# ELU's last step in four of the eight attention units: from one VectorE instruction to a ReLU on ScalarE and two instructions on GpSimd

## The chip, the cores and the metric

The kernel runs on one core of one Trainium2 chip, alone. The metric is the device time of one execution in microseconds (us), as the median of three runs.

## What is computed

Two stages stand one behind the other on four graphs of 512 rows and 512 columns (2048 rows in all). The first is a graph attention network of two layers with 8 heads of 64 columns each; its adjacency is the layer-normed input. The second is a mixture of 16 routed experts and one shared expert, which is two thirds of the time and isn't touched.

```python
def gat_layer(x, adj, W, a_self, a_neigh, b):
    feat = jnp.einsum('nf,hfo->hno', x, W)
    attn_self = jnp.einsum('hno,ho->hn', feat, a_self)
    attn_neigh = jnp.einsum('hno,ho->hn', feat, a_neigh)
    e = jax.nn.leaky_relu(attn_self[:, :, None] + attn_neigh[:, None, :], 0.2)
    e = e + MASK_VAL * (1.0 - adj)[None, :, :]
    alpha = jax.nn.softmax(e, axis=-1)
    out = jnp.einsum('hnm,hmo->hno', alpha, feat) + b[:, None, :]
    out = jnp.transpose(out, (1, 0, 2)).reshape(out.shape[1], -1)
    return jax.nn.elu(out)
...
h = gat_layer(ctx, layernorm(x), W0, ...)
x = x + gat_layer(h, layernorm(x), W1, ...)
x = x + experts(layernorm(x))
```

ELU of v is v where v is positive and exp(v) - 1 where it isn't.

## The kernel before, in words

**Units and rows.** The attention stage is worked off in eight units, one per graph and layer, in the order of a list: `UNITS = ((0, 0), (1, 0), (0, 1), (2, 0), (1, 1), (3, 0), (2, 1), (3, 1))`. The first number is the graph, the second the layer. A unit has 32 rows (8 heads by 4 chunks of 128 rows of the graph), and all units together have 256. Every engine runs its own loop over the row number r, with its instructions written out in an order fixed by hand; they meet only through semaphores.

**What a row passes through.** VectorE makes two rows' leaky values at a time (`slope_step`, L1002) and then the masked score of row r with its extreme value (`score_step`, L1013) into a ring of five places (`RING = 5`). GpSimd turns the score's sign and adds the extreme value (`from_max`, L489). TensorE transposes the row (`transpose_step`, L1382), two rows ahead of the row that it mixes. ScalarE takes the exponential (`exp_step`, L700), and TensorE multiplies it by the features (`mix_step`, L1397). In one turn of its loop TensorE transposes row r + 2, does a piece of the next unit's preparation, and mixes row r. After every fourth row VectorE takes a reciprocal (L1023), for which it waits until row r - 5 is mixed, and ScalarE scales the values out of PSUM (`value_step`, L789).

**ELU.** Two heads are one part p of 128 x 512 values (p = 0 to 31, four to a unit: `p // HP` is the unit). ScalarE makes min(v, 0) and its exponential in row 8p + 12 (`elu_exp_step`, L797 and L799), into the tile `neg`. VectorE ends it in row 8p + 18 (`elu_step`, L1036): one instruction that adds -1 to `neg` and takes the maximum with the value. In layer 0 the result goes to `h_sb` (a part of the tile that the profile calls attention), in layer 1 back into the value's tile (`pos` for even p, `prod` for odd p), and GpSimd adds it to `x_sb` in row 8p + 19 (`add_residual`, L517).

**Who waits for it.** The layer-1 unit of a graph is prepared during the unit ahead of it. For that TensorE transposes the four parts of `h_sb` (`turn_h`, L1414) in rows 1, 3, 5 and 7 of that unit, the k-th of them once part k of the layer-0 unit has its ELU (`elu_done`) and the bank is free: ScalarE copies the transposed part out as a rounded high half (L723), and VectorE takes the low half from the bank (`turned_low`, L1052) six rows later in its own loop, in rows 7, 9, 11 and 13 of the unit. For unit 2 (graph 0, layer 1) the four parts are p = 0 to 3, and the fourth is transposed in row 39.

**GpSimd's other work.** In its loop stand also the masks of graphs 1, 2 and 3, each in six rows (`mask_normalize` L530, `mask_scale` L535), which begin in rows 25, 40 and 104, the bias of the features (L526), two short jobs on the weights (L498, L506), and in the last unit the low halves of the first shared expert's weights (L554). VectorE's score of a unit's first row waits for that graph's mask.

Of the kernel before, what the change touches and what calls it, by code (L numbers as in the profile page):

```python
# [5 lines left out]
def gat_then_experts(nc, x, ctxT, W0, as0, an0, b0, W1, as1, an1, b1, gateT, experts, out):  # L6
# [58 lines left out]
    with ctx:  # L65
# [193 lines left out]
        FEATURES_AT = ((16, 19, 22, 25), (17, 21, 25, 29))  # L259
        EVAC_LAG, BIAS_LAG = 2, 5  # L260

        def down_bank(t):
# [49 lines left out]
        elu_exp = sem("elu_exp")  # L312
        elu_done = sem("elu_done")
        x2_ready = sem("x2_ready")
        moe_set = sem("moe_set")
# [147 lines left out]
        def _(pool):  # L463
# [39 lines left out]
            def w1_low_part(k):  # L503
# [3 lines left out]
                                        ALU.subtract).then_inc(w1_low, 1)  # L507

            def add_residual(p):

# [54 lines left out]
            for r in range(TILES + TAIL):  # L565
# [10 lines left out]
                if r in W1_LOW_AT:  # L576
                    w1_low_part(W1_LOW_AT.index(r))
                if r % 8 == 3 and 0 <= (r - 19) // 8 < TILES // 8:
                    add_residual((r - 19) // 8)
                n = (r - R * (NU - 1) - SPLIT_LOW_AT) // 2  # L580
# [102 lines left out]
        def _(act):  # L683
# [108 lines left out]
            def elu_exp_step(p):  # L792

                if p >= 1:
                    act.wait_ge(elu_done, p)
                act.wait_ge(value_ready, 2 * p + 2)
                nc.scalar.activation(neg[:], (pos, prod)[p % 2][:], ACT.Relu, scale=-1.0).then_inc(min_ready, 1)  # L797
                act.wait_ge(min_ready, p + 1)
                nc.scalar.activation(neg[:], neg[:], ACT.Exp, scale=-1.0).then_inc(elu_exp, 1)  # L799

# [144 lines left out]
        def _(dve):  # L945
# [79 lines left out]
            def elu_step(p):  # L1025

                u, j = p // HP, p % HP
                g, l = UNITS[u]
                dve.wait_ge(elu_exp, p + 1)
                if l == 0:  # L1030
                    if g >= 1:
                        dve.wait_ge(prep_done, first_step[unit_of[g - 1, 1]] + j + 1)
                    out_ = h_sb[:, :, j * P:(j + 1) * P]
                else:
                    out_ = values[p % 2]
                nc.vector.scalar_tensor_tensor(out_, below_zero, -1.0, values[p % 2], ALU.add, ALU.max).then_inc(elu_done, 1)  # L1036

# [65 lines left out]
            for r in range(TILES + TAIL):  # L1103
# [5 lines left out]
                if r % NC == 0 and 0 <= (r - 8) // NC < TILES // NC:  # L1109
                    reciprocal_step((r - 8) // NC)  # L1110
                if r % 8 == 2 and 0 <= (r - 18) // 8 < TILES // 8 - 1:
                    elu_step((r - 18) // 8)
# [43 lines left out]
            second_low(0)  # L1156
            elu_step(TILES // 8 - 1)
            second_low(1)
# [565 lines left out]
```

## Time and profile before

| | |
|---|---|
| median of three runs | 1228.19 us (1227.19 to 1229.21) |
| the profiled execution's own time | 1229.15 us |
| its span, first to last instruction | 1227.5 us |
| attention stage | from about 28 us to about 478 us of the span |
| TensorE busy | 1172.7 us (96%) |
| VectorE busy | 798.2 us (65%) |
| GpSimd busy | 670.3 us (55%) |
| ScalarE busy | 579.2 us (47%) |
| mean granted TensorE clock | 0.988 |

A busy share is an average over both stages. TensorE's ends are modelled, so its busy time says little on how near it is to its limit; what counts for a change in the attention stage is which engine the others wait for there, stretch by stretch. The clock is given as a share of full speed (2.4 GHz): 0.50 is 1.2 GHz.

### The profile page before, as it was taken

The page shows a single profiled execution, that of the slowest core. Times are in us where ns is not written, and L with a number is a line of the kernel's source. Part 1 is how long each engine was busy: PE and PEld are TensorE (multiplying, and loading weights), DVE is VectorE, ACT ScalarE, POOL GpSimd, SP SyncE. Part 2 cuts the span into 40 slices and gives each one's busy share as a digit, 9 for nine tenths or more (in the row PEclk, how much of TensorE's full clock was granted, in tenths as well). Part 3 has the DMA queues.
Part 4 walks back from the last instruction along what each step waited for, and adds up shares of the span by engine and source line. Part 5 has one row for each costly group of instructions (what it writes and reads, how often), then busy time and mean ns, then how long its engine had stood idle before and what let it go on. Part 6 is the DMA issues. An engine that isn't in the chain of part 4 may idle for free.

```text
span 1227.5 us, 26123 instructions
## 1 busy us (share of the span) xinstructions
PE 1172.7 (96%) x7801; PEld 1077.9 (88%) x7802; DVE 798.2 (65%) x1683; ACT 579.2 (47%) x1312; POOL 670.3 (55%) x793
## 2 busy tenths in 40 slices
PE   4989999999999989999999899999999999999996
PEld 1878999898898989999989889999999999998896
DVE  4889799989988796119889245443555454554642
ACT  2567677677667677343333433322333342442431
POOL 3776557556454666345544645544554545555653
PEclk9989999999999989999999999999999999999998
DMA  6311121221221332411111365564565665666553
GB/s 197 107 41 45 36 63 53 82 63 44 75 69 44 107 144 92 161 15 26 18 18 18 85 177 125 118 138 77 150 148 149 146 147 142 149 150 149 135 93 60
DMA packets 50686, 118.35 MB, mean 96 GB/s; under 512 B 10800, under 2 KB 11824, under 8 KB 50608
## 3 DMA queue, kind: packets, MB, share of 16 engines
q0 software_dynamic: 18832, 43.26, 19.8%
q1 hardware_dynamic: 31776, 74.10, 18.5%
q8 instruction: 43, 0.70, 0.2%
q14 instruction: 35, 0.29, 0.1%
HBM read 85.23 MB, written 32.11 MB: 96 GB/s over the span
## 4 chain that ended last, share of the span: by engine, by line
PE 65%; DVE 10%; DMA 8%; issue 8%; POOL 5%; ACT 1%; DVEq 1%; POOLq 0%; SPq 0%; ACTq 0%
PE o_ps L1397 13%; DMA out_rows<-t_sb,sidx 8%; PE tr_ps L1382 7%; PE o_ps L1566 6%; PE o_ps L1567 6%; PE o_ps L1568 6%; PE f_ps L1581 4%; PE f_ps L1583 4%; PE f_ps L1582 4%; DVE attention L1013 3%; PE f_ps L1593 2%; DVE f_ps L1002 2%; PE tr_ps L1566 2%; PE tr_ps L1567 2%; PE tr_ps L1568 2%
## 5 line engine op out<-in xcount | busy, mean ns | idle before, releaser
L489 POOL TENSOR_SCALAR attention<-attention,mx 128x512 f32<-128x512 f32 x256 | 188.5, 739 | 164.7 <-DVE mx L1013 162.5
L1566 PE MATMUL o_ps<-split,xT_hi 128*128 (+1 forms) x720 | 240.9, 335 | 3.1 <-DVE xT_lo L1308 3.1
L1567 PE MATMUL o_ps<-split,xT_hi 128*128 (+1 forms) x720 | 233.0, 324 | 0.0
L1568 PE MATMUL o_ps<-split,xT_lo 128*128 (+1 forms) x720 | 232.0, 322 | 0.0
L637 POOL DMA_INDIRECT out_rows<-t_sb,sidx x72 | 122.2, 1697 | 163.3 <-DVE t_sb L1322 92.1
L700 ACT ACTIVATE attention<-tr_ps 128x512 f32<-128x512 f32 x256 | 152.7, 602 | 111.8 <-PE tr_ps L1382 110.0
L1002 DVE SCALAR_TENSOR_TENSOR f_ps<-f_ps,scol,t_sb 128x512 f32<-128x512 f32 x256 | 180.7, 752 | 9.6 <-ACT f_ps L693 4.8
L1382 PE MATMUL tr_ps<-ident,attention 128*128 128x128 f32 x1024 | 162.5, 283 | 16.3 <-POOL attention L489 12.9
L1304 DVE TENSOR_TENSOR hid<-sg,o_ps 128x352 f32<-128x352 f32 x73 | 37.9, 519 | 185.3 <-ACT sg L847 185.1
L1382 PEld LDWEIGHTS tr_ps<-ident,attention 128*128 128x128 f32 x1024 | 126.1, 159 | 20.4 <-POOL attention L489 19.6
L1397 PEld LDWEIGHTS o_ps<-feat_even,attention 128*128 128x128 f32 x1024 | 132.8, 199 | 10.4 <-issue 8.5
L1566 PEld LDWEIGHTS o_ps<-split,xT_hi 128*128 128x128 f32 x720 | 135.3, 188 | 6.8 <-issue 6.8
L1567 PEld LDWEIGHTS o_ps<-split,xT_hi 128*128 128x128 f32 x720 | 135.6, 188 | 0.0
L1397 PEld LDWEIGHTS o_ps<-attention 128*128 128x128 f32 x1024 | 131.0, 195 | 5.2
L1568 PEld LDWEIGHTS o_ps<-split,xT_lo 128*128 128x128 f32 x720 | 135.4, 188 | 0.0
L1397 PE MATMUL o_ps<-feat_even,attention 128*128 128x65 f32 x1024 | 134.8, 276 | 0.0
L1581 PE MATMUL f_ps<-split,hidT_hi 128*128 (+3 forms) x312 | 130.4, 418 | 3.8 <-POOL hidT_lo L596 3.8
L847 ACT ACTIVATE sg<-o_ps 128x352 f32<-128x352 f32 x73 | 33.9, 464 | 208.0 <-PE o_ps L1568 208.0
L1013 DVE CUSTOM_DVE_ANT_0 attention<-f_ps,attention 128x512 f32<-128x512 f32 x192 | 128.9, 681 | 3.2 <-POOL attention L535 3.1
L1397 PE MATMUL o_ps<-attention 128*128 128x65 f32 x1024 | 130.9, 272 | 0.0
L1583 PE MATMUL f_ps<-split,hidT_lo 128*128 (+3 forms) x312 | 123.8, 397 | 0.0
L1582 PE MATMUL f_ps<-split,hidT_hi 128*128 (+3 forms) x312 | 122.9, 394 | 0.0
(248 smaller groups left out, 2205.1 us busy)
## 6 DMA issues: line engine op xcount, KB each, us to landing
w_stage<-in_experts SPq DMA_DIRECT2D x36, 704.0 KB, 5.8
t_sb<-t_rows SPq DMA_DIRECT2D x64, 256.0 KB, 3.3
w_stage<-in_experts SPq DMA_DIRECT2D x18, 768.0 KB, 7.0
x_sb<-in_x SPq DMA_DIRECT2D x4, 1024.0 KB, 7.1
out_rows<-x_sb SPq DMA_DIRECT2D x4, 1024.0 KB, 5.7
xn_rows<-x_sb SPq DMA_DIRECT2D x4, 1024.0 KB, 4.6
out_rows<-t_sb POOLq DMA_DIRECT2D x16, 256.0 KB, 4.1
out_rows<-t_sb,sidx POOLq DMA_INDIRECT x72, 4.9
```

The source lines that it names most:

```text
L489: nc.gpsimd.tensor_scalar(ring[:, r % RING, :], ring[:, r % RING, :], -1.0, mx[:, r % RING:r % RING + 1], ALU.mult, ALU.add).then_inc(shif ...
L700: nc.scalar.activation(eT[:, r % RING_T, :, :], tr_ps[:, r % 2, :, :], ACT.Exp).then_inc(exp_ready, 1)
L1002: nc.vector.scalar_tensor_tensor(z_ps[:, r % 2, :], t_ps, scol[:, u % 2, c, h:h + 1], t_sb[:, q % 2, :], ALU.add, ALU.min).then_inc(z_read ...
L1013: nc.vector.tensor_tensor_reduce(out=ring[:, slot, :], in0=z_ps[:, r % 2, :], in1=masks[UNITS[u][0]][:, c, :], scale=1.0, scalar=3.0e38, o ...
L1382: last = nc.tensor.transpose(tr_ps[:, r % 2, m, :], ring[:, r % RING, m * P:(m + 1) * P], ident[:])
L1397: last = nc.tensor.matmul(mix_ps(q)[:, c, :], eT[:, r % RING_T, m, :], feats[u % 2][:, m, h, :], start=(m == 0), stop=(m == NC - 1))
L1566: nc.tensor.matmul(bank, xT_hi[:, i, k, :], hi, start=(k == 0), stop=False)
L1567: nc.tensor.matmul(bank, xT_hi[:, i, k, :], lo, start=False, stop=False)
L1568: last = nc.tensor.matmul(bank, xT_lo[:, i, k, :], hi, start=False, stop=(k == KC - 1))
L1581: nc.tensor.matmul(bank, hidT_hi[0:rows, c, :], hi, start=(first and c == 0), stop=False)
L1582: nc.tensor.matmul(bank, hidT_hi[0:rows, c, :], lo, start=False, stop=False)
L1583: last = nc.tensor.matmul(bank, hidT_lo[0:rows, c, :], hi, start=False, stop=(final and c == DC - 1))
```

## The change

`ELU_BY_POOL = (0, 2, 4, 7)` names four units (graph 0 layer 0, graph 0 layer 1, graph 1 layer 1, graph 3 layer 1). For their 16 parts VectorE's instruction is gone. ScalarE takes, between the two instructions that it had, a ReLU of the value in its own place. GpSimd, in row 8p + 19 behind its other work of that row and ahead of `add_residual`, adds -1 to `neg` in its own place, waits for that instruction's own semaphore `elu_less_one`, and adds `neg` and the rectified value. The other 16 parts stay on VectorE. The last part (p = 31), which VectorE did behind its loop, between two pieces of the weights, goes to GpSimd too.

```diff
+        ELU_BY_POOL = (0, 2, 4, 7)
+
+        def elu_out(p):
+
+            u, j = p // HP, p % HP
+            return h_sb[:, :, j * P:(j + 1) * P] if UNITS[u][1] == 0 else values[p % 2]
+
+        def elu_place_free(engine, p):
+
+            u, j = p // HP, p % HP
+            g, l = UNITS[u]
+            if l == 0 and g >= 1:
+                engine.wait_ge(prep_done, first_step[unit_of[g - 1, 1]] + j + 1)
+            if j == 0 and p > 0:
+                engine.wait_ge(elu_done, p)
...
+            def elu_step(p):
+
+                pool.wait_ge(elu_exp, p + 1)
+                elu_place_free(pool, p)
+                nc.gpsimd.tensor_scalar(below_zero, below_zero, -1.0, None, ALU.add).then_inc(elu_less_one, 1)
+                pool.wait_ge(elu_less_one, HP * ELU_BY_POOL.index(p // HP) + p % HP + 1)
+                nc.gpsimd.tensor_tensor(elu_out(p), below_zero, values[p % 2], ALU.add).then_inc(elu_done, 1)
...
                 if r % 8 == 3 and 0 <= (r - 19) // 8 < TILES // 8:
+                    if (r - 19) // 8 // HP in ELU_BY_POOL:
+                        elu_step((r - 19) // 8)
                     add_residual((r - 19) // 8)
...
                 nc.scalar.activation(neg[:], (pos, prod)[p % 2][:], ACT.Relu, scale=-1.0).then_inc(min_ready, 1)
                 act.wait_ge(min_ready, p + 1)
+                if p // HP in ELU_BY_POOL:
+                    nc.scalar.activation((pos, prod)[p % 2][:], (pos, prod)[p % 2][:], ACT.Relu)
                 nc.scalar.activation(neg[:], neg[:], ACT.Exp, scale=-1.0).then_inc(elu_exp, 1)
...
-                if r % 8 == 2 and 0 <= (r - 18) // 8 < TILES // 8 - 1:
+                if r % 8 == 2 and 0 <= (r - 18) // 8 < TILES // 8 and (r - 18) // 8 // HP not in ELU_BY_POOL:
                     elu_step((r - 18) // 8)
...
             second_low(0)
-            elu_step(TILES // 8 - 1)
             second_low(1)
```

On GpSimd, at rows 40 to 45, where the mask of graph 2 is made (tile `w_stage`; each L489 is `from_max` of one row r, the first one here of row 41), the program stood like this before:

```order
L530 TENSOR_SCALAR w_stage<-x_sb,minus_mean,rstd 128x512
L489 TENSOR_SCALAR attention<-attention,mx 128x512
L530 TENSOR_SCALAR w_stage<-x_sb,minus_mean,rstd 128x512
L535 TENSOR_SCALAR w_stage<-w_stage 128x512
L489 TENSOR_SCALAR attention<-attention,mx 128x512
L530 TENSOR_SCALAR w_stage<-x_sb,minus_mean,rstd 128x512
L535 TENSOR_SCALAR w_stage<-w_stage 128x512
L489 TENSOR_SCALAR attention<-attention,mx 128x512
L535 TENSOR_SCALAR w_stage<-w_stage 128x512
```

and stands like this now (line numbers of the changed file: L505 is `from_max`, L554 and L559 are the mask, L529 and L531 the new step):

```order
L554 TENSOR_SCALAR w_stage<-x_sb,minus_mean,rstd 128x512
L505 TENSOR_SCALAR attention<-attention,mx 128x512
L554 TENSOR_SCALAR w_stage<-x_sb,minus_mean,rstd 128x512
L559 TENSOR_SCALAR w_stage<-w_stage 128x512
L505 TENSOR_SCALAR attention<-attention,mx 128x512
L554 TENSOR_SCALAR w_stage<-x_sb,minus_mean,rstd 128x512
L559 TENSOR_SCALAR w_stage<-w_stage 128x512
L529 TENSOR_SCALAR neg<-neg 128x512
L531 TENSOR_TENSOR attention<-neg,prod 128x4x128
L505 TENSOR_SCALAR attention<-attention,mx 128x512
L559 TENSOR_SCALAR w_stage<-w_stage 128x512
```

The ELU of p = 3, which stood on VectorE behind the score of row 42, stands on GpSimd behind `from_max` of rows 42 and 43 and four mask instructions.

On ScalarE, around row 36 (part p = 3), the three lines of ELU stand ahead of the exponential of row 37 (L726) and of the second copied part of `h_sb` (L749, L723 before). Now:

```order
L726 ACTIVATE attention<-tr_ps 128x512
L823 ACTIVATE neg<-prod 128x512
L826 ACTIVATE prod<-prod 128x512
L827 ACTIVATE neg<-neg 128x512
L726 ACTIVATE attention<-tr_ps 128x512
L749 ACTIVATE split<-f_ps 128x512
```

The row L826 is new there, and everything behind it in ScalarE's queue comes after one more instruction.

## Rows read from the trace of the kernel before

**Rows 1.** The page's chain of work that ended last: share of the span by engine.
```profile
PE 65%; DVE 10%; DMA 8%; issue 8%; POOL 5%; ACT 1%; DVEq 1%; POOLq 0%; SPq 0%; ACTq 0%
```
**Rows 2.** Durations of single instructions: ns, least/median/most, first and last start.
```profile
L1036 DVE SCALAR_TENSOR_TENSOR attention<-neg,pos x8: 685/687/690, 60.4 to 362.6; 128x512 f32<-128x512 f32 x8
L489 POOL TENSOR_SCALAR attention<-attention,mx x256: 683/692/1073, 28.2 to 473.5; 128x512 f32<-128x512 f32 x128
L535 POOL TENSOR_SCALAR attention<-attention x8: 613/616/627, 84.5 to 218.5; 128x512 f32<-128x512 f32 x8
L517 POOL TENSOR_TENSOR x_sb<-x_sb,pos x8: 1271/1276/1292, 175.6 to 478.3; 128x512 f32<-128x512 f32 x8
```
**Rows 3.** GpSimd behind a wait on itself (timeline; total of waits); two ScalarE instructions in a row.
```profile
1.31 0.29 POOL L466 TENSOR_SCALAR_AFFINE_SELECT ident<-ident 128x128 f32<-128x128 f32 x1 [0.24 <-POOL ident L464]
...
POOL xg L626 <- POOL gidx L623: 33.9, 38, 1.0
...
442.17 1.07 ACT L700 ACTIVATE attention<-tr_ps 128x512 f32<-128x512 f32 x2
```
**Rows 4.** Timelines of VectorE and GpSimd, rows 22 to 32: start us, us, instruction, [idle before].
```profile
76.33 0.23 DVE L975 RECIPROCAL rstd<-rstd 128x12 f32<-128x12 f32 x1 [0.80 <-ACT rstd L836]
79.97 0.68 DVE L1036 SCALAR_TENSOR_TENSOR attention<-neg,prod 128x512 f32<-128x512 f32 x1
80.14 1.06 POOL L489 TENSOR_SCALAR attention<-attention,mx 128x512 f32<-128x512 f32 x1 [1.34 <-DVE mx L1013]
90.83 0.69 DVE L1013 CUSTOM_DVE_ANT_0 attention<-f_ps,attention 128x512 f32<-128x512 f32 x1 [3.10 <-POOL attention L535]
```
**Rows 5.** Timelines of ScalarE, VectorE, GpSimd and TensorE, rows 37 to 43.
```profile
102.88 0.59 ACT L723 ACTIVATE split<-f_ps 128x512 fp32r<-128x512 f32 x1
103.62 0.68 DVE L1052 TENSOR_TENSOR split<-f_ps,split 128x512 fp32r<-128x512 f32 x1
106.33 1.07 POOL L489 TENSOR_SCALAR attention<-attention,mx 128x512 f32<-128x512 f32 x1 [0.33 <-DVE mx L1013]
110.13 0.61 POOL L535 TENSOR_SCALAR w_stage<-w_stage 128x512 f32<-128x512 f32 x1
108.19 0.63 PE L1414 MATMUL f_ps<-ident,attention 128*128 128x128 f32 x4 [0.55 <-DVE split L1052]
```
**Rows 6.** TensorE's timeline at idle stretches; stretches with granted clock (the figure before the last two).
```profile
72.28 1.09 PE L1382 MATMUL tr_ps<-ident,attention 128*128 128x128 f32 x4 [2.49 <-POOL attention L489]
78.00:79.00 1.00, 1.00 (x4) 0.52 (x3) 1.00 (x3) 0.20 (x1) 0.80 (x2) 0.58 0.00 0
448.46 0.63 PE L1382 MATMUL tr_ps<-ident,attention 128*128 128x128 f32 x4 [1.25 <-ACT attention L700]
452.88 1.11 PE L1382 MATMUL tr_ps<-ident,attention 128*128 128x128 f32 x4 [2.94 <-POOL attention L489]
461.00:463.00 2.00, 2.00 (x20) 2.00 (x19) 2.00 (x5) 1.50 (x3) 1.01 (x2) 0.97 0.00 0
```
**Rows 7.** Timelines of ScalarE and TensorE, rows 101 to 108.
```profile
207.45 0.59 ACT L723 ACTIVATE split<-f_ps 128x512 fp32r<-128x512 f32 x1
217.29 0.66 PE L1382 MATMUL tr_ps<-ident,attention 128*128 128x128 f32 x4 [0.49 <-POOL attention L489]
```
**Rows 8.** Timelines of GpSimd and TensorE, rows 171 and 172.
```profile
319.74 1.28 POOL L517 TENSOR_TENSOR x_sb<-x_sb,prod 128x512 f32<-128x512 f32 x1
323.61 0.60 PE L1382 MATMUL tr_ps<-ident,attention 128*128 128x128 f32 x4
```
**Rows 9.** The chain (first row) and timelines of GpSimd and TensorE, rows 242 to 253.
```profile
446.89 0.60 DVE pos L1036
...
452.79 1.27 POOL L517 TENSOR_TENSOR x_sb<-x_sb,pos 128x512 f32<-128x512 f32 x1
455.39 1.06 PE L1382 MATMUL tr_ps<-ident,attention 128*128 128x128 f32 x4
471.72 0.66 PE L1382 MATMUL tr_ps<-ident,attention 128*128 128x128 f32 x4 [0.30 <-POOL attention L489]
```

More of the change, by code:

```diff
@@ L313, in gat_then_experts @@
         elu_done = sem("elu_done")
+        elu_less_one = sem("elu_less_one")
         x2_ready = sem("x2_ready")
@@ L1025, in elu_step @@
             def elu_step(p):
-                u, j = p // HP, p % HP
-                g, l = UNITS[u]
                 dve.wait_ge(elu_exp, p + 1)
[L1030 to L1036, printed above, removed]
+                elu_place_free(dve, p)
+                nc.vector.scalar_tensor_tensor(elu_out(p), below_zero, -1.0, values[p % 2], ALU.add, ALU.max).then_inc(elu_done, 1)
             def sum_products(n):
```

## The prediction

> **What bounds the kernel now.** First the page's chain of work that ended last: 65% of it is TensorE, VectorE has 10%, GpSimd 5%, ScalarE 1% [rows 1]. For the change only the attention stage counts, so I walked that chain in order of time there, and then read each engine's timeline where the chain leaves TensorE. It does so in five stretches: 28 to 108 us, 196 to 217, 303 to 320, 372 to 378 and 436 to 472. In them VectorE sets the pace, except where the masks or the last weights put GpSimd in front: 80 to 91, 211 to 217 and 465 to 472. Between them TensorE works without a gap, so a delay of TensorE at the end of one stretch is never made up.
>
> The instruction that VectorE loses takes 0.69 us [rows 2], and 0.60 of the chain [rows 9]. Of its 32 runs eight lie on that chain, and seven of these belong to the four units (at 60.5, 94.1, 106.2, 198.7, 305.7, 317.8 and 446.9 us).
>
> **The price of the pieces.** The new instruction with -1 in place is like the mask's L535 (0.62), the addition like L517 (1.28) [rows 2]. Between them GpSimd waits for its own semaphore: nearest is L466 with 0.24 us, far above lies the wait of a gather for its index copy, 33.9 us over 38, so 0.9 [rows 3]; nothing at all is the lower end. I take 0.24, as there too a plain instruction follows one. The step then costs GpSimd 0.62 + 0.24 + 1.28 = 2.14, less an overlap of 0.04 with the next: **2.1 us** (1.9 to 2.8), for 0.60 on VectorE.
>
> GpSimd gets something back. `from_max` takes 0.69, but 1.06 when VectorE's ELU instruction runs beside it (79.97 and 80.14 us) [rows 2, 4]. Without that one, 0.37 is gained once per part, where GpSimd is behind.
>
> The Trainium skill, SBUF — State Buffer, section "Who interferes with whom", says why: a VectorE instruction with two SBUF inputs and a GpSimd instruction that reads SBUF hold each other off, for the whole of an instruction. By that rule `from_max` would have waited until 80.65 and 0.51 would come back each time, which makes the sum 0.4 us smaller; the row shows 0.37.
>
> A page speaks against the change: the Trainium skill, GPSIMD Engine Reference, section "Engine selection", gives two-input elementwise work to VectorE, since GpSimd is about 2x slower there and about even with one input. The trace has 1.28 against 0.69, a factor of 1.86. With the page's factor an addition would be 1.38, and the sum 0.4 us larger.
>
> The ReLU on ScalarE is one more 128x512 instruction; two such take 1.07 together [rows 3], so one more adds between 0.47 (1.07 less one alone at 0.60) and 0.54; I take 0.52. It holds back all that stands behind it in ScalarE's queue.
>
> **Place A, rows 26 to 43.** (1) VectorE is 0.60 earlier from 60.5 us, but at 76.33 it waits 0.80 for ScalarE [rows 4], whose queue now holds the ReLU of p = 1 (+0.52): 0.1 is left. (2) At 80.14 GpSimd begins an unbroken stretch with the mask of graph 1, and VectorE waits 3.10 for its end [rows 4]. The step of p = 1 stands inside: -0.1 - 0.37 + 2.1 = +1.6 at 90.83. (3) The ELU of p = 2 is gone from VectorE: +1.0. (4) ScalarE's second copy of `h_sb` ended at 102.88 + 0.59 = 103.47, and VectorE's low half began at 103.62 [rows 5]; with +1.0 and the ReLU of p = 3 ahead the copy ends at 105.02, so VectorE is at +1.4. (5) `from_max` of row 42 starts at 106.33 + 1.4. From there on GpSimd doesn't wait: mask of row 43 ends at 110.13 + 0.61 + 1.4 - 0.37 = 111.8, and the step of p = 3 at 113.9. (6) TensorE's fourth transposition of `h_sb` needs that part. It ran at 108.19 after 0.55 us of idle time [rows 5], and now runs at 114.0: **+5.8 us**. TensorE's work ahead of it ends at about 107.6 + 1.4 = 109.0, so it idles about 5 us.
>
> **The clock.** An idle stretch of 2.49 us and one of 2.94 are followed by matmuls at half clock (1.2 GHz; 1.09 and 1.11 for four transpositions, against 0.60), one of 1.25 is not. After them TensorE works from 72.28 to about 78.8 and from 452.88 to about 461.1 before it is at 2.4 GHz again [rows 6]. Half of 6.6 and of 8.2 us is lost, 3.3 to 4.1; I take 3.7. In A idle time is longer than in either, and TensorE is the bound behind it, so **+3.7**. A: 9.5.
>
> **Place B, rows 98 to 108.** VectorE gains 0.60 at 198.7, but the ReLU of p = 11 makes ScalarE's copy end at 207.45 + 0.59 + 0.52 = 208.56 [rows 7], where VectorE's low half began at 208.19: +0.4 there. From row 106 GpSimd is in front with the mask of graph 3, with + 0.4 - 0.37 + 2.1 ahead of its residual sum. TensorE's transposition at 217.29 waited for it [rows 7] and comes **2.1** later. It was idle for 0.5 to 0.7 before it (the ends are modelled), 0.2 of VectorE's gain brings TensorE there sooner, and the idle time becomes about 3.0. That is above both idle times that the clock didn't survive, so **+3.7** again. B: 5.8.
>
> **Place C, rows 162 to 172.** The same loss of VectorE's gain behind ScalarE. GpSimd has no mask here: its residual sum moves from 319.74 to about 321.6, `from_max` of row 172 ends at 323.5, and TensorE wanted it at 323.61 [rows 8]: **0**.
>
> **Place D, rows 242 to 253.** VectorE is 0.60 earlier from 446.81. The step of p = 28 then keeps GpSimd: its residual sum starts at 452.79 - 0.6 + 2.1 = 454.3, `from_max` of row 244 ends at 456.3, for a transposition that began at 455.39 (0.2 of that start is overlap) [rows 9]: +0.7. The rest of the stretch carries it on; from 465 us GpSimd is in front, with -0.37 and the step of p = 29: TensorE's start at 471.72 [rows 9] comes 0.7 - 0.37 + 2.1 = **+2.4** later.
>
> The twelve parts not named have their step where GpSimd or VectorE has slack; p = 30 and 31 run beside the first experts' matmuls. What hides them is VectorE's wait for TensorE's mixing; were it gone, each would cost up to 2.1 less 0.60.
>
> **Sum.** 5.8 + 3.7 + 2.1 + 3.7 + 0 + 2.4 = 17.7. The profiled execution took 1229.15, so 1246.9; it stands 0.96 above the median of 1228.19, which gives **1245.9 us**.
>
> **The rivals.**
> - Only A drops the clock. B's idle time is near those that did it, and it is the difference of two small numbers. 17.7 - 3.7: 1242.2. Chance 0.2.
> - The clock falls once more, at D (idle about 2 us ahead of row 252) or between rows 27 and 28, where GpSimd's step adds idle time. Or GpSimd's own wait is 0.9, five times 0.7 more. 17.7 + 3.7: 1249.6. Chance 0.26.
> - No idle stretch costs clock: 10.3, so 1238.5. Only A's length speaks against it, and strongly. Chance 0.08.
> - Faster: the step is hidden. GpSimd is only 55% busy, and VectorE's seven instructions leave the chain, 7 x 0.60 = 4.2: 1224.0. The point from which this decides is place A: GpSimd must end the step of p = 3 before 108.2, when `from_max` and the mask alone keep it until 110.74 [rows 5]. Chance 0.05.
> - The change doesn't show: gains of 4.2 and losses cancel within 0.2% (about 2.5 us, what a measurement of this kernel can tell from none), say if TensorE reached its fourth transposition late for another reason. Chance 0.04.
>
> **How the numbers follow.** The forecast has 0.37, the rivals the rest. From 1237 (no clock lost, the step at 1.9 instead of 2.1, which takes off 1) to 1252 (the clock lost once more and the step 0.5 dearer at five places) lie the first three rivals and the forecast. Faster by over 0.2% has 0.05, within it 0.04, slower 0.91.
>
> **What would show it.** TensorE waits some 5 us for GpSimd's new addition ahead of its fourth transposition of `h_sb` in row 39, then has a granted clock of 0.50 for 6 to 8 us; the attention stage ends some 18 us later; VectorE waits about 1.6 us longer for the mask of graph 1; `from_max` with 1.06 is gone in the four units; the experts' part keeps its length. Wrong would make it: GpSimd's two instructions well under 2.1 together, or a clock that stays up over 5 idle us, or TensorE making up for delays between the stretches, which this trace doesn't show.

## The result, and the profile after

| | before | changed |
|---|---|---|
| median | 1228.7 us (1227.19 to 1238.42, 4 runs) | 1263.51 us (1255.68 to 1267.92, 4 runs) |
| ratio to before, 95% interval | | 1.0278 (1.0252 to 1.0305) |
| the profiled execution | 1229.15 us, span 1227.5 | 1264.36 us, span 1262.7 |
| mean granted TensorE clock | 0.988 | 0.968 |

The change costs 34 us. The forecast had 17.7 us and a range that ended at 1252: the sign and the first wait were right, the size was not. (Ratios are formed within rounds, so they can differ a little from the quotient of two medians.)

From the page of the changed kernel: the span, busy time by engine, the granted clock in 40 slices, the chain that ended last, and two groups of instructions (busy, mean ns | idle before, releaser).

```profile
span 1262.7 us, 26159 instructions
PE 1190.8 (94%) x7801; PEld 1094.6 (87%) x7802; DVE 789.3 (63%) x1667; ACT 587.9 (47%) x1328; POOL 703.4 (56%) x825
PEclk9887998899999997999999999999999999999999
PE 72%; DVE 8%; POOL 7%; issue 5%; ACT 3%; DMA 3%; DVEq 1%; POOLq 0%; ACTq 0%; SPq 0%
L505 POOL TENSOR_SCALAR attention<-attention,mx 128x512 f32<-128x512 f32 x256 | 183.2, 720 | 160.6 <-DVE mx L1041 159.3
L1402 PE MATMUL tr_ps<-ident,attention 128*128 128x128 f32 x1024 | 169.3, 292 | 29.1 <-POOL attention L505 23.3
```

VectorE has 9 us less to do (798.2 before), GpSimd 33 us more (670.3 before). TensorE does the same work and is busy 18 us longer (1172.7 before), at a lower clock. On the chain, VectorE lost 2 points and GpSimd gained 2 against [rows 1]; TensorE gained 7.

The first surprise is in the durations. Single instructions of the changed kernel (ns, least/median/most, first and last start): GpSimd's -1, its addition, ScalarE's new ReLU, `from_max` and the mask.

```profile
L529 POOL TENSOR_SCALAR neg<-neg x16: 1487/1490/1524, 59.9 to 517.8; 128x512 f32<-128x512 f32 x16
L531 POOL TENSOR_TENSOR attention<-neg,prod x2: 1259/1264/1269, 83.1 to 115.7; 128x512 f32<-128x512 f32 x2
L826 ACT ACTIVATE pos<-pos x8: 629/630/632, 51.7 to 503.2; 128x512 f32<-128x512 f32 x8
L505 POOL TENSOR_SCALAR attention<-attention,mx x256: 685/692/1070, 27.7 to 505.1; 128x512 f32<-128x512 f32 x128
L559 POOL TENSOR_SCALAR attention<-attention x8: 617/618/627, 80.9 to 240.1; 128x512 f32<-128x512 f32 x8
```

L529 takes 1.49 us each of its 16 times, where the forecast took the mask's 0.62 [rows 2]; the mask itself still takes 0.62. The addition is the 1.28 forecast. The whole step is seen on GpSimd's timeline, first p = 0, then p = 3 in row 43 (`from_max`, mask, step):

```profile
59.87 1.52 POOL L529 TENSOR_SCALAR neg<-neg 128x512 f32<-128x512 f32 x1
61.48 1.27 POOL L531 TENSOR_TENSOR attention<-neg,pos 128x512 f32<-128x512 f32 x1
...
110.11 0.69 POOL L505 TENSOR_SCALAR attention<-attention,mx 128x512 f32<-128x512 f32 x1 [1.58 <-DVE mx L1041]
...
113.53 0.62 POOL L559 TENSOR_SCALAR w_stage<-w_stage 128x512 f32<-128x512 f32 x1
114.12 1.49 POOL L529 TENSOR_SCALAR neg<-neg 128x512 f32<-128x512 f32 x1
115.69 1.26 POOL L531 TENSOR_TENSOR attention<-neg,prod 128x512 f32<-128x512 f32 x1
```

From 59.87 to 62.75 the step of p = 0 takes 2.9 us: 1.52, a gap of 0.09, and 1.27; from 114.12 to 116.94, where `from_max` follows, that of p = 3 takes 2.8. The same step of p = 9 stands in row 91, with the residual sum behind it:

```profile
203.81 1.50 POOL L529 TENSOR_SCALAR neg<-neg 128x512 f32<-128x512 f32 x1
205.39 1.27 POOL L531 TENSOR_TENSOR prod<-neg,prod 128x512 f32<-128x512 f32 x1
206.74 1.27 POOL L541 TENSOR_TENSOR x_sb<-x_sb,prod 128x512 f32<-128x512 f32 x1
```

Against before, TensorE and VectorE now wait like this:

```profile
78.40 0.63 PE L1402 MATMUL tr_ps<-ident,attention 128*128 128x128 f32 x4 [1.19 <-ACT attention L726]
85.08 0.66 PE L1402 MATMUL tr_ps<-ident,attention 128*128 128x128 f32 x4 [1.40 <-POOL attention L505]
87.09 1.12 PE L1402 MATMUL tr_ps<-ident,attention 128*128 128x128 f32 x4 [0.52 <-POOL attention L505]
90.06 0.69 DVE L1041 CUSTOM_DVE_ANT_0 attention<-f_ps,attention 128x512 f32<-128x512 f32 x1 [5.10 <-POOL attention L559]
117.00 1.11 PE L1434 MATMUL f_ps<-ident,attention 128*128 128x128 f32 x4 [5.57 <-POOL attention L531]
208.73 0.66 PE L1402 MATMUL tr_ps<-ident,attention 128*128 128x128 f32 x4 [1.44 <-POOL attention L505]
210.52 1.06 PE L1402 MATMUL tr_ps<-ident,attention 128*128 128x128 f32 x4
238.93 1.11 PE L1402 MATMUL tr_ps<-ident,attention 128*128 128x128 f32 x4 [3.65 <-POOL attention L505]
479.48 1.12 PE L1402 MATMUL tr_ps<-ident,attention 128*128 128x128 f32 x4 [2.57 <-POOL attention L505]
501.38 0.66 PE L1402 MATMUL tr_ps<-ident,attention 128*128 128x128 f32 x4 [2.09 <-POOL attention L505]
```

The wait for the addition ahead of the fourth transposition of `h_sb` is there at 117.00, with the 5 us foretold. Others are not in the forecast's sum: 1.19 at 78.40, with the first stretch below beginning at 80 us, 1.40 and 0.52 ahead of the transpositions of rows 28 and 29 (85 to 87 us), 1.44 at 208.73, 2.09 ahead of row 252. Behind the last three, four transpositions take 1.06 to 1.12, at once or one turn later. Stretches of the changed kernel, with the busy time of TensorE, its weight loads, VectorE, ScalarE and GpSimd, and then the granted clock:

```profile
79.00:84.00 5.00, 4.68 (x23) 3.50 (x21) 4.03 (x12) 2.94 (x9) 4.92 (x6) 0.66 0.19 57
86.00:101.00 15.00, 14.48 (x77) 14.35 (x76) 7.27 (x19) 6.85 (x15) 11.24 (x15) 0.54 0.06 17
114.00:128.00 14.00, 11.00 (x54) 10.84 (x55) 5.97 (x14) 4.98 (x12) 7.47 (x10) 0.51 0.07 20
209.00:217.00 8.00, 8.00 (x47) 8.00 (x45) 4.04 (x12) 3.83 (x7) 5.14 (x8) 0.57 0.10 29
236.00:244.00 8.00, 5.08 (x21) 3.97 (x22) 4.04 (x10) 3.51 (x9) 6.67 (x9) 0.57 0.46 166
479.00:493.00 14.00, 11.41 (x55) 11.22 (x56) 10.94 (x25) 6.60 (x15) 12.30 (x13) 0.51 0.07 20
503.00:510.00 7.00, 6.71 (x33) 6.72 (x34) 0.18 (x1) 3.13 (x6) 7.00 (x8) 0.51 0.00 0
```

An eighth stretch, of 6.8 us, lies at 55 to 63 us. Added up from windows of 1 us between 0 and 560 us, TensorE was at 1.2 GHz for 71.7 us in the changed kernel's profiled execution, and for 17.1 us in that of before (72 to 79 and 450 to 462 us). These sums leave out the start: ahead of about 45 us the windows of before show 1.00, though four transpositions took 1.05 us there. Where TensorE is the bound, half of such a stretch is lost: up to 27 us for the 54.6 more.

**Where the time went, by place.** ScalarE's scaling of the values (L789 before, L815 after) marks every fourth row. Its start in row 47, before and then changed:

```profile
120.43 0.93 ACT L789 ACTIVATE prod<-o_ps,rec 128x64 f32<-128x64 f32 x4
```

```profile
134.33 0.52 ACT L815 ACTIVATE prod<-o_ps,rec 128x64 f32<-128x64 f32 x2
```

From 120.43 to 134.33, the changed kernel is 13.9 us late there. The same difference for all 64 of them gives this table (the last column is an experiment below):

| place | forecast | changed | `less_one_two_ops` |
|---|---|---|---|
| start, to row 7 | 0 | -4.2 | -3.8 |
| A, rows 8 to 47 | 9.5 | 18.1 | 12.1 |
| rows 48 to 95 | 0 | 4.9 | 0.8 |
| B, rows 96 to 111 | 5.8 | 5.1 | 3.6 |
| rows 112 to 183, with C | 0 | 3.1 | 0.8 |
| rows 184 to 255, with D | 2.4 | 7.8 | 2.9 |
| behind row 255 | 0 | 0.5 | -2.1 |
| span | 17.7 | 35.2 | 14.2 |

The start is nothing of the change: the first stretch at half clock ended earlier in this execution. A transposition at 36.68 took 0.61 us in the changed kernel; in before they took 1.05 until 43.78. It varies from run to run by some 4 us.

### The profile page after: what moved, and what is told of

Its sections match the earlier page's. It is cut to its first block, busy times and chain, and to the rows that moved or that the text cites. A ratio compares the mean times of both kernels' runs of the same rounds, so it can differ in the third digit from the quotient of the medians.

```text
span 1262.7 us, 26159 instructions
## 1 busy us (share of the span) xinstructions
PE 1190.8 (94%) x7801; PEld 1094.6 (87%) x7802; DVE 789.3 (63%) x1667; ACT 587.9 (47%) x1328; POOL 703.4 (56%) x825
## 3 DMA queue, kind: packets, MB, share of 16 engines
q1 hardware_dynamic: 31776, 74.10, 17.7%
## 4 chain that ended last, share of the span: by engine, by line
PE 72%; DVE 8%; POOL 7%; issue 5%; ACT 3%; DMA 3%; DVEq 1%; POOLq 0%; ACTq 0%; SPq 0%
PE o_ps L1417 13%; PE o_ps L1586 7%; PE o_ps L1587 7%; PE o_ps L1588 7%; PE tr_ps L1402 7%; PE f_ps L1601 5%; PE f_ps L1603 5%; PE f_ps L1602 5%; DMA out_rows<-t_sb,sidx 2%; PE f_ps L1613 2%; PE tr_ps L1573 2%; DVE attention L1041 2%; PE tr_ps L1586 1%; PE tr_ps L1587 1%; PE tr_ps L1588 1%
## 5 line engine op out<-in xcount | busy, mean ns | idle before, releaser
L505 POOL TENSOR_SCALAR attention<-attention,mx 128x512 f32<-128x512 f32 x256 | 183.2, 720 | 160.6 <-DVE mx L1041 159.3
L726 ACT ACTIVATE attention<-tr_ps 128x512 f32<-128x512 f32 x256 | 152.6, 601 | 138.6 <-PE tr_ps L1402 137.4
L1402 PE MATMUL tr_ps<-ident,attention 128*128 128x128 f32 x1024 | 169.3, 292 | 29.1 <-POOL attention L505 23.3
L1030 DVE SCALAR_TENSOR_TENSOR f_ps<-f_ps,scol,t_sb 128x512 f32<-128x512 f32 x256 | 180.8, 752 | 13.2 <-ACT f_ps L719 7.1
L1402 PEld LDWEIGHTS tr_ps<-ident,attention 128*128 128x128 f32 x1024 | 131.1, 164 | 34.1 <-POOL attention L505 32.4
L1417 PEld LDWEIGHTS o_ps<-feat_even,attention 128*128 128x128 f32 x1024 | 135.9, 203 | 11.0 <-issue 8.6
L1417 PEld LDWEIGHTS o_ps<-attention 128*128 128x128 f32 x1024 | 138.1, 204 | 5.2
L1417 PE MATMUL o_ps<-feat_even,attention 128*128 128x65 f32 x1024 | 137.7, 280 | 0.0
L1417 PE MATMUL o_ps<-attention 128*128 128x65 f32 x1024 | 137.4, 280 | 0.0
```

The lines of the kernel that those rows point to most:

```text
L505: nc.gpsimd.tensor_scalar(ring[:, r % RING, :], ring[:, r % RING, :], -1.0, mx[:, r % RING:r % RING + 1], ALU.mult, ALU.add).then_inc(shif ...
L726: nc.scalar.activation(eT[:, r % RING_T, :, :], tr_ps[:, r % 2, :, :], ACT.Exp).then_inc(exp_ready, 1)
L1030: nc.vector.scalar_tensor_tensor(z_ps[:, r % 2, :], t_ps, scol[:, u % 2, c, h:h + 1], t_sb[:, q % 2, :], ALU.add, ALU.min).then_inc(z_read ...
L1402: last = nc.tensor.transpose(tr_ps[:, r % 2, m, :], ring[:, r % RING, m * P:(m + 1) * P], ident[:])
L1417: last = nc.tensor.matmul(mix_ps(q)[:, c, :], eT[:, r % RING_T, m, :], feats[u % 2][:, m, h, :], start=(m == 0), stop=(m == NC - 1))
```

## The experiments

One theory stood at the beginning: the loss is GpSimd's step, 0.7 us dearer than forecast because of the -1 instruction, in five places where GpSimd is in front, and TensorE's clock multiplies it. Rivals: ScalarE's ReLU holds up more than thought; the place of the step in GpSimd's order (behind the mask) and not its price makes it; a single long wait makes most of it. Each run has its own numbers below. A half-clock time is always counted in the profiled execution, as above.

### The -1 with a second operation

```diff
-nc.gpsimd.tensor_scalar(below_zero, below_zero, -1.0, None, ALU.add)
+nc.gpsimd.tensor_scalar(below_zero, below_zero, -1.0, 1.0, ALU.add, ALU.mult)
```

> The changed kernel, but GpSimd's instruction with -1 is written with two operations (add -1, times 1.0) in place of one; the result is the same. In the changed kernel it took 1.49 us, against 0.62 for the mask's instruction, which has two. Theory 1, form: the one-operation form is what is slow; this one takes 0.6 to 0.7 us, a step costs GpSimd 2.0 instead of 2.8, and the five steps on the path give back 0.85 each, 4 us, and some of the clock with them: 1245 to 1258. Rival, the addition of -1 in place is slow as such (its tile, its value): still 1.5 us and 1263.

Measured: 1246.05 us (1243.37 to 1254.29), ratio 1.017 (1.0128 to 1.0211). The group and the step of p = 3 in its trace, with the transposition that waited for it:

```profile
L529 POOL TENSOR_SCALAR neg<-neg 128x512 f32<-128x512 f32 x16 | 10.0, 625 | 1.8 <-ACT neg L827 1.8
...
108.09 0.63 POOL L529 TENSOR_SCALAR neg<-neg 128x512 f32<-128x512 f32 x1
108.81 1.26 POOL L531 TENSOR_TENSOR attention<-neg,prod 128x512 f32<-128x512 f32 x1
...
110.12 1.12 PE L1434 MATMUL f_ps<-ident,attention 128*128 128x128 f32 x4 [4.72 <-POOL attention L531]
109.00:124.00 15.00, 13.88 (x64) 12.31 (x65) 5.97 (x14) 5.47 (x12) 5.68 (x8) 0.54 0.06 19
```

The same sum with a multiplication by 1 added takes 0.625 us in place of 1.49. With it the step is 2.0 us, and the kernel is 17 us faster by the medians (13 by the ratios). The chain that ended last runs through the step of eight parts here (p = 1, 3, 9, 11, 17, 19, 28 and 29; in the changed kernel through these and p = 18 and 31), so its 0.85 us account for at most 7 us of that, and for less where the step had some slack. The rest goes with the clock: TensorE was at 1.2 GHz for 37.5 us here against 71.7. The four transpositions start at 110.12, the execution having begun 3.8 us ahead, so they are 110.12 - 108.19 + 3.84 = 5.8 us late, what the forecast's steps 1 to 6 give. Up to row 47 it loses 12.1; the clock so costs 6.3 and not 3.7.

### Unit 0 alone, and the other three alone

```diff
-        ELU_BY_POOL = (0, 2, 4, 7)
+        ELU_BY_POOL = (0,)
```

The last part (p = 31) stays on VectorE, where it stood before.

> Only unit 0 (graph 0, layer 0; p = 0 to 3) gets the new form of ELU, the other units keep VectorE's. Theory 1: the loss sits where GpSimd's queue (masks, then the step) sets TensorE's start, and in the clock that each such idle stretch costs; unit 0 has the steps of rows 27 and 43 and four of the eight stretches at half clock, so it carries more than half of the 35 us: 1245 to 1250. Rival, every one of the 16 parts costs about the same (2.2 us): a quarter, 1237.

Measured: 1243.89 us, ratio 1.0123 (1.009 to 1.0155). The shift is -4.1 at the start, 12.8 by row 47, 12.85 still at row 239, 14.8 at row 255. So A loses 16.9, and nothing is made up or lost for 190 rows behind it: a delay at place A persists. The last 2.0 us, in rows 240 to 255, have no moved step beside them: there TensorE was at half clock for 20.5 us, against 10.2 in the kernel before. The clock fell ahead of the transposition of row 242, behind an idle time of 1.24 us. The kernel before had 1.25 us ahead of the same row, and its transposition took 0.63 us [rows 6]; here it took 1.08:

```profile
461.32 1.08 PE L1403 MATMUL tr_ps<-ident,attention 128*128 128x128 f32 x4 [1.24 <-ACT attention L726]
```

So the length of one idle time doesn't tell whether the clock falls.

```diff
-        ELU_BY_POOL = (0, 2, 4, 7)
+        ELU_BY_POOL = (2, 4, 7)
```

> The complement: units 2, 4 and 7 get the new form, unit 0 keeps VectorE's. Theory 1: places B and D with their clock, about 15 us of the 35: 1240 to 1248. Rival, the same cost for each part: three quarters, 1255. If the two parts together give much less or more than 35 us, the clock's stretches are not tied to places.

Measured: 1249.41 us, ratio 1.019 (1.0155 to 1.0225). Shifts: -0.5 up to row 87, 2.1 at row 103, 7.7 at row 111, 12.5 at row 159, 14.5 at row 247, 20.7 at row 255. The twelve parts cost 21 us without place A, where the forecast had 8.2 for B to D. 41.0 us were at half clock. The stretch at place B (221 to 229 us) is there in both kernels. But the one behind row 91, with the same steps beside it, is not there, and one at place C (310 to 318 us) is, which the changed kernel doesn't have: the same steps bring the clock down in one kernel and not in the other. By ratios the two halves add to 1.0313, the whole is 1.0278, so they are about additive.

### The ReLU alone

```diff
+                if p // HP in (0, 2, 4, 7):
+                    nc.scalar.activation((pos, prod)[p % 2][:], (pos, prod)[p % 2][:], ACT.Relu)
...
-                nc.vector.scalar_tensor_tensor(out_, below_zero, -1.0, values[p % 2], ALU.add, ALU.max)
+                nc.vector.scalar_tensor_tensor(out_, below_zero, -1.0, values[p % 2], ALU.add,
+                                               ALU.add if u in (0, 2, 4, 7) else ALU.max)
```

> The kernel before with ScalarE's ReLU alone, for the same 16 parts; VectorE ends ELU as before in one instruction, which adds -1 and then adds the rectified value instead of taking the maximum. Nothing is given to GpSimd. Theory 1: ScalarE has slack; 0 to 2 us, 1228 to 1230. Rival, the ReLU holds up the exponentials behind it and TensorE with them, 0.5 us in each of 16 parts and the clock: 1236 or more.

Measured: 1229.26 us, ratio 1.0009 (0.9996 to 1.0022). The shift grows in steps of about 0.3 to 1.7 us at row 255. ScalarE's share in the loss is about 1 us, and 2.7 at the upper end of the interval; the rest is GpSimd's.

### The step ahead of the mask

```diff
+                if r % 8 == 3 and 0 <= (r - 19) // 8 < TILES // 8 and (r - 19) // 8 // HP in ELU_BY_POOL:
+                    elu_step((r - 19) // 8)
...
-                    if (r - 19) // 8 // HP in ELU_BY_POOL:
-                        elu_step((r - 19) // 8)
                     add_residual((r - 19) // 8)
```

The step stands directly behind `from_max` of its row; with the two-operation form.

> The kernel with the two-operation form (1246.05), and GpSimd's step stands directly behind the score's sign change of its row, ahead of bias, mask and weights. Theory 1: what costs is the place in GpSimd's queue; in row 43 the step ends 1.4 us sooner, and TensorE's fourth transposition, which came 1.9 us later than in the kernel before, comes 0.5 later, with an idle stretch of some 3.3 us in place of 4.7. The masks end no sooner, so the rest stays: 1240 to 1244. Rival, the mask behind the step is now what is late and the clock still falls: 1246.

Measured: 1246.23 us, ratio 1.0133 (1.0113 to 1.0152): beside the median of `less_one_two_ops`, and below its ratio of 1.017, with intervals that overlap. The transposition in row 39 came no earlier:

```profile
116.97 1.11 PE L1434 MATMUL f_ps<-ident,attention 128*128 128x128 f32 x4 [3.37 <-POOL attention L531]
```

This execution began 3.8 us later than that of `less_one_two_ops` did, so the transposition comes at 116.97 - 3.8 = 113.2 on that scale, 3.1 later than there. The wait itself is 1.3 us shorter than 4.72, as the order would have it. But TensorE was at half clock from 88 to 103 us, and in `less_one_two_ops` only from 85 to 90. The longer stretch costs up to 5 us, which is more than the order saves. VectorE waits 5.3 us for the mask of graph 1 in both. Ahead of the mask or behind it, the step's price stays in the same stretch of GpSimd's work. So the order is not the main cause: most of the loss is there either way. What the order alone is worth isn't settled; by the ratios it may be up to some us.

### TensorE kept at work through its longest wait

```diff
             def turn_h(u, k):
...
+                if u == 2 and k == 3:
+                    for _ in range(46):
+                        nc.tensor.transpose(o_ps[:, 1, 288:288 + P], ident[:], ident[:])
```

> The changed kernel, with 46 needless transpositions of the identity on TensorE, about 5 us at full clock, ahead of its wait for part 3 in row 39, where it was idle for 5.57 us. They write unused columns of a bank. Theory 1, the clock is what idle time costs: the stretch of 13.6 us at 1.2 GHz behind this wait goes away, TensorE is the bound there, so 4 to 7 us are won: 1257 to 1260. Rival, the wait alone costs and the clock falls anyway or costs nothing: 1263 to 1264.

Measured: 1257.1 us (1253.93 to 1257.5), ratio 1.022 (1.0199 to 1.024), 6.4 us below the changed kernel's median. The wait and the stretch behind it:

```profile
119.44 0.66 PE L1437 MATMUL f_ps<-ident,attention 128*128 128x128 f32 x4 [0.57 <-POOL attention L531]
119.00:135.00 16.00, 15.56 (x124) 13.62 (x124) 11.85 (x28) 9.65 (x23) 8.16 (x12) 1.00 0.12 35
```

TensorE still has to wait for GpSimd, but idles for 0.57 us of it only, and the clock stays at 2.4 GHz. From row 39 to row 47 this kernel loses 5.1 us (6.21 to 11.28), the changed kernel 10.1 (3.78 to 13.90). So the fall of the clock behind row 39 costs 5 us.

```diff
+            if u == 2 and k == 3:
+                for _ in range(40):
+                    nc.tensor.transpose(o_ps[:, 1, 288:288 + P], ident[:], ident[:])
```

The same with 40 of them, in the kernel with the two-operation form:

> The two-operation form (1246.05) with 40 needless transpositions (4.4 us at full clock) ahead of TensorE's wait in row 39, where it was idle for 4.72 us and then ran at 1.2 GHz for 13.7 us. Theory 1: that stretch cost 6.3 us and goes: 1239 to 1241. Rival, the clock falls there all the same, or as long at the next wait: 1246.

Measured: 1244.46 us (1239.22 to 1247.88, 8 runs), ratio 1.0109 (1.0077 to 1.0142).

```profile
85.43 1.12 PE L1402 MATMUL tr_ps<-ident,attention 128*128 128x128 f32 x4 [2.19 <-POOL attention L505]
118.64 0.66 PE L1437 MATMUL f_ps<-ident,attention 128*128 128x128 f32 x4 [0.35 <-POOL attention L531]
```

The gain at row 39 is there (4.2 us from row 39 to 47, against 10.5 in `less_one_two_ops`), but most of it had been lost ahead of it: from the start to row 39 this execution loses 8.4 us and that of `less_one_two_ops` 1.6, and at 85.43 the clock had fallen again. It was the second longest of the eight (1247.4). At half clock it was for 37.6 us in all, as long as without the filling (37.5). By the ratios it is faster by 0.6%, with intervals that overlap. Taking away one fall gains little when another comes.

### The same filling where TensorE is not the bound

```diff
             def transpose_step(r):
+                if r == 243:
+                    for _ in range(26):
+                        nc.tensor.transpose(o_ps[:, 0, 288:288 + P], ident[:], ident[:])
```

In the kernel before, at its own fall of 450 us [rows 6].

> The kernel before, with 26 needless transpositions on TensorE (2.9 us at full clock) ahead of its wait in row 241, where it idles for 3 us while VectorE works through the statistics of graph 2 and the clock then is at 1.2 GHz for 10.2 us. Theory 1: the clock stays up, and of the half of 10.2 us all but what VectorE's and GpSimd's pace takes back is won, 2 to 4 us: 1223 to 1225.5 against 1227.3. Rival, the slow stretch lay beside VectorE's own work, or falls later instead: 1227.

Measured: 1228.34 us (12 runs), ratio 1.0004 (0.9988 to 1.0019). Two stretches of it, and one of the kernel before:

```profile
449.00:467.00 18.00, 14.59 (x127) 13.75 (x127) 17.69 (x45) 10.81 (x27) 13.59 (x15) 1.00 0.11 42
467.00:471.00 4.00, 4.00 (x24) 4.00 (x23) 3.62 (x11) 2.57 (x8) 4.00 (x6) 0.57 0.40 147
```

```profile
451.00:461.00 10.00, 8.12 (x40) 8.12 (x41) 8.96 (x24) 4.68 (x11) 8.38 (x10) 0.50 0.09 27
```

The 10 us at half clock at this place are gone, 3.4 us of them come back at 467 us, and nothing is gained that the interval would show (it ends at 1.5 us). In both, VectorE is busy for about nine tenths of the stretch or more and sets its pace. Half the time at half clock is lost only where TensorE is the bound; the forecast's 3.7, taken in part from this stretch, was not a price that this stretch had paid.

### Part 3 on VectorE

```diff
+        PARTS_BY_POOL = [p for p in range(4 * NU) if p // 4 in ELU_BY_POOL and p != 3]
```

with the three conditions of the change reading this list in place of `ELU_BY_POOL`; everything else as changed, the one-operation form too.

> The changed kernel, but part 3 (the last of unit 0) keeps VectorE's instruction, without the ReLU; 15 parts have the new form. Theory 1: this one step, behind the mask in row 43, makes TensorE wait 5.57 us and costs 13.6 us at half clock behind it: 10 to 12 us come back, 1252 to 1254. Rival, each part costs the same: 2 us come back, 1261.

Measured: 1256.21 us, ratio 1.0211 (1.019 to 1.0233), only 7 us below the changed kernel. Its transposition in row 39 waits 0.55 us only, but the one at row 28 does:

```profile
86.55 0.65 PE L1406 MATMUL tr_ps<-ident,attention 128*128 128x128 f32 x4 [2.91 <-POOL attention L509]
112.97 0.63 PE L1438 MATMUL f_ps<-ident,attention 128*128 128x128 f32 x4 [0.55 <-DVE split L1077]
```

Place A costs 7.5 us here (-2.7 at the start, 4.8 at row 47) against 18.1 in the changed kernel, so the 10 to 12 us did come back at their place in this execution. But rows 48 to 255 cost 22.6 against 20.8, and half-clock time is 71.7 us in both. So the wait that the forecast saw as the main one is worth 7 us in the median, and most of the loss lies elsewhere.

### Five steps left on VectorE

```diff
+        PARTS_BY_POOL = [p for p in range(4 * NU) if p // 4 in ELU_BY_POOL and p not in (1, 3, 11, 28, 29)]
```

The five parts of the forecast's places A, B and D, with the two-operation form.

> The two-operation form (1246.05), with VectorE's instruction kept for five parts: 1 and 3 (around the masks in unit 0), 11 (with the mask of graph 3), 28 and 29 (beside the weights' low halves). Eleven parts go to GpSimd. Theory 1: places A, B and D are the whole loss, since elsewhere GpSimd has slack; 1227 to 1232. It is the likeliest version to match or beat the kernel before, if VectorE's relief counts anywhere. Rival, each part costs 1.2 us by itself (18.7 over 16): 1242.

Measured: 1229.78 us (12 runs), ratio 1.0002 (0.9979 to 1.0024). Row 39:

```profile
106.63 0.63 PE L1438 MATMUL f_ps<-ident,attention 128*128 128x128 f32 x4 [0.54 <-DVE split L1077]
```

Shifts between -1.6 and 0.1, and 17.1 us at half clock, the number of before. The loss of the two-operation form comes with these five steps. The other eleven parts together cost nothing that the interval would show (0.24%, 3 us): in the profiled execution 0.8 us is lost in rows 88 to 95 and 0.7 at place C, and about as much won back in rows 32 to 35 and 244 to 247. The changed kernel's slower form wasn't tried with these five parts spared.

### Other units, and one unit without masks

```diff
-        ELU_BY_POOL = (0, 2, 4, 7)
+        ELU_BY_POOL = (1, 3, 5, 6)
```

The one-operation form; the last part stays on VectorE.

> As many parts move, in the changed kernel's own slow form, but of the other four units (1, 3, 5 and 6), whose steps stand in rows where TensorE mostly sets the pace and GpSimd makes no mask. Theory 1: place is everything; a step of 2.8 us is hidden by the three rows that GpSimd is ahead, at most some tenths each: 1228 to 1233. Rival, a step of 2.8 us in GpSimd's queue holds TensorE up anywhere: 1250 or more.

Measured: 1236.78 us (10 runs), ratio 1.0051 (1.0022 to 1.008), between the two forecasts. Sixteen parts at 2.8 us cost 6 to 9 us here. In the profiled execution, the longest of the ten (1241.86), 7.2 of the 13.2 us of shift come at once, between rows 199 and 207, where `turn_h` waits for part 23:

```profile
378.71 1.49 POOL L529 TENSOR_SCALAR neg<-neg 128x512 f32<-128x512 f32 x1
...
381.60 0.66 PE L1435 MATMUL f_ps<-ident,attention 128*128 128x128 f32 x4 [2.89 <-POOL attention L531]
383.55 1.06 PE L1403 MATMUL tr_ps<-ident,attention 128*128 128x128 f32 x4
```

It is the pattern of place A: the last part of a layer-0 unit is needed for the next unit within a few rows, and one idle time of 2.89 us is followed by 10 us at half clock.

```diff
-        ELU_BY_POOL = (0, 2, 4, 7)
+        ELU_BY_POOL = (4,)
```

Two-operation form, place C alone:

> Only unit 4 (graph 1, layer 1) in the two-operation form: two of its four parts were on the chain through VectorE, and GpSimd has no mask there. Theory 1: VectorE's gain of 0.6 each is eaten by ScalarE's ReLU ahead of the copy of h and by GpSimd's queue: same time, 1227 to 1230. Rival, VectorE's gain stays: 1226 to 1227.

Measured: 1229.95 us (12 runs), ratio 0.9996 (0.9973 to 1.0018); shifts of 0.1 to 0.7 at rows 159 to 183. Its trace has 23.9 us at half clock, but no time that the rounds could tell.

## Why the prediction was wrong, step by step

**What held.** The sign, and the place of the first wait: TensorE's fourth transposition of `h_sb` waits 5.57 us for GpSimd's addition and then works at 1.2 GHz. With the step at the price that the forecast gave it, the chain of six steps in place A comes out as computed, 5.8 us late (`less_one_two_ops`). VectorE waits 5.10 us for the mask of graph 1, 2.0 longer than before (forecast 1.6). `from_max` gave back what was forecast: 188.5 us in all before, 183.2 after, 5.3 for 16 parts or 0.33 each (forecast 0.37); by the rule of the Trainium skill, SBUF — State Buffer, section "Who interferes with whom", 0.51 would have come back (an estimate), so the measurement stays below it. The ReLU takes 0.63 us, and costs the kernel about 1 us over 16 parts, at most 2.7. C, forecast at 0, costs 0.8 in the profile of `less_one_two_ops` and nothing that the time of `unit4_two_ops` shows. B costs 5.1 (forecast 5.8).

**The step that failed first: "The new instruction with -1 in place is like the mask's L535 (0.62)".** It took 1.49. L535 was the nearest row by engine, shape and opcode, but it adds -1 and then multiplies, and the new one only adds. So the step was 2.8 us and not 2.1. By itself that is up to 6 us (0.7 at the nine steps of the attention stage that lie on the changed kernel's chain), where the range had "0.5 dearer at five places"; it counts for more by what it did to the clock. The form alone is worth 13 to 17 us. The own-semaphore wait went the other way, 0.09 for 0.24. The Trainium skill, GPSIMD Engine Reference, section "Engine selection", has one-input work on GpSimd at roughly line rate, which the forecast took as about even with VectorE; the two-operation form agrees (0.625, beside 0.69 for VectorE's instruction of that size), the one-operation form is 2.4 times that, and the measurement decides.

**The step that failed second, and by more: the clock, two falls at 3.7 us.** The forecast read a rule out of three idle times (2.49 and 2.94 fell, 1.25 did not [rows 6]). The runs show idle times of 1.40 with 0.52 behind it, and of 1.44, followed by half clock, one of 1.24 too (`unit0_only`), and three stretches of 13.6 us, where the longest before was 10.2. So the changed kernel has eight stretches at half clock where the forecast had four, two of before and two new ones. The one that could be taken alone (row 39) costs 5 us (`filled_wait`), 6.3 in the two-operation form. And of the two rows that gave 3.7, one had cost nothing (`before_filled`).

**What follows from both.** Rows 48 to 95 (forecast 0, measured 4.9) hold both errors in one: a step 0.7 us longer than forecast uses up the slack that "the twelve parts not named" were given, then the clock falls. In row 91 the step ends at 206.66, `from_max` is late behind the residual sum, TensorE waits 1.44 us, and is at half clock from 209 to 217 us. C (0, 3.1) holds the first alone: the changed kernel has no stretch at half clock there. With the shorter step both places lose 0.8. D (forecast 2.4, measured 7.8) has both: 13.7 us at half clock where before had 10.2, and 6.8 more behind the wait of 2.09.

`less_one_two_ops` lands at 1246.05, beside the forecast's 1245.9. That is in part chance: A is 2.6 us dearer than forecast, B 2.2 cheaper, rows 48 to 95 and C together 1.6 dearer, and the profiled execution began 3.8 us early. By its ratio of 1.017 it stands at 1249.

**Of the rivals,** "the clock falls once more, or GpSimd's own wait is 0.9" was the nearest, at 1249.6 too small by 14 us. The clock fell at both places that it named: at the transpositions of rows 28 and 29, and at D behind the one of row 252, where TensorE was idle for 2.09 us (it had about 2). The step was dearer too, but not by GpSimd's own wait, which is 0.09. The faster one is not borne out even where the step is hidden (`five_steps_spared`): of the seven VectorE instructions that lay on the chain for 4.2 us, five belong to parts that this kernel moved at no cost, and the ratio is 1.0002. In these runs no division of the work among the parts was measurably faster than before.

**Open.** Which idle times let the clock fall isn't settled. 1.25 us (448 us, before) did not, 1.24 ahead of the same row did (`unit0_only`), as did 1.19 (78.40, changed) and 1.44 (208.73); half-clock stretches moved between executions of nearly the same program. How much of the 35 us is clock is bounded by the half-clock time (27 us at most) and measured by itself at row 39 alone. Why one operation takes longer than two is open too.

## What to carry to other kernels

Price an instruction by a row with the same number of operations and operands, not by its opcode and tile. Where the trace has none, let the range reach above the dearest row of that engine and tile: one addition took 1.49 us here, more than the two-input addition's 1.27. Where that engine feeds TensorE, a delay of 1 us at a tight place can cost several: each idle time it adds may be followed by a stretch at half clock (3 to 27 us here), which costs up to half its length where TensorE is the bound and nothing where another engine is. Before work is moved to an engine with slack on average, list the rows in which it is in front: here, with the step of 2.0 us, five steps of sixteen brought the whole loss.

## What the hardware showed that was not expected

- GpSimd's `tensor_scalar` on 128x512 float32 in place took 1.49 us with one operation (add -1; least 1.487 and most 1.524 of 16) and 0.625 us with two (add -1, multiply by 1), with nothing else changed in the kernel. The two-tile addition took 1.26 to 1.28, and 2.42 once.
- Between an instruction of GpSimd and the next that waits for its semaphore lay 0.09 us (108.09 + 0.63 to 108.81).
- TensorE's half-clock time went from 17.1 us to 71.7 through a change that doesn't touch TensorE. With steps of 2.0 us it was 37.5, and 17.1 again once five of those were left on VectorE (without the start in each).
- Transpositions of no use kept the granted clock at 1.00 through a wait of some 5 us (`filled_wait`) and through VectorE's stretch at 450 us (`before_filled`, until 467 us); the first gained 5 us at its place, the second nothing.
- An idle time of 1.25 us ahead of row 242 left the clock at 2.4 GHz in the kernel before, and one of 1.24 us ahead of the same row was followed by 1.2 GHz in `unit0_only`.
